# Layer 2: the first four heads from masked whole q and k in fp32, q and k parts sent once, FFN rows quantised and turned in later heads

### What is the reference?

```python
# layer 2: 16 heads of 8 features, relative places for keys and values
q, k, v = split(xn @ w_attn)                       # each (B, 16, T, 8)
rel = tril(idx[:, None] - idx[None, :])
att = q @ k.T * scale + einsum('bhtd,tsd->bhts', q, embk[rel])
att = softmax(where(causal, att, -inf))
y   = att @ v + einsum('bhts,tsd->bhtd', att, embv[rel])
s   = y @ w_proj
# its FFN: rows quantised to FP4 in blocks of 16, hidden width 352
h = silu(fp4(xn) @ fp4(w_gate).T) * (fp4(xn) @ fp4(w_up).T)
g = fp4(h) @ fp4(w_down).T
x = x + s * silu(g)
# layer 3: 16 heads, q and k through latents and rope, then a causal softmax, and a top-2 of 8 experts FFN
```

### What does the change do?

A part of q or k is sent once, and the loads repeat it: three loads a chunk for q and three for k. In layer 2 the first four heads no longer use the parts: q is masked to the rows of one head (`q_head`), all 128 rows of k in fp32 stand against it, and the places are laid out for every head (`place_all`), so the scores of head 0 need no transfer of q or k. The items of head 0 are woven between the gate and up products, whose banks are moved to `pT` and `pY`, and k's second and third part are made between them. The hidden rows are quantised at two steps a head in heads 1 to 12, and turned in heads 13, 14 and 15, where `by_places` has ended. TensorE's order behind the last item is written out. Layer 3 sends and loads its parts in the new way.

```diff
+Q_RUNS = ((0, 0, 0, 3), (3, 1, 0, 2), (5, 2, 0, 1))
+K_RUNS = ((0, 0, 1, 3), (3, 0, 1, 2), (5, 0, 0, 1))
+TERM_LOADS = len(Q_RUNS) + len(K_RUNS)
+def send_part(eng, dram, parts, j, sem):
     whole = dram[:, :]
-    for j in which:
-        eng.wait_ge(*made[j])
-        for n, of in enumerate(TERMS):
-            if of[side] == j:
-                dst = bass.AP(whole.tensor, whole.offset + n * HD * HN * S, [[S, HN], [HN * S, HD], [1, S]])
-                eng.dma_start(dst, parts[:, j, :]).then_inc(sem, 16)
-def load_terms(eng, dst, dram, chunk, sem):
+    dst = bass.AP(whole.tensor, whole.offset + j * HD * HN * S, [[S, HN], [HN * S, HD], [1, S]])
+    eng.dma_start(dst, parts[:, j, :]).then_inc(sem, 16)
+def load_run(eng, dst, dram, run, chunk, sem):
+    n, part, step, count = run
     heads = slice(chunk * CHUNK, (chunk + 1) * CHUNK)
-    src = dram[:, chunk * CHUNK * S:(chunk + 1) * CHUNK * S]
-    eng.dma_start(dst[0:KR6, heads, :].rearrange("r h t -> r (h t)"), src).then_inc(sem, 16)
+    whole = dram[:, :]
+    src = bass.AP(whole.tensor, whole.offset + part * HD * HN * S + chunk * CHUNK * S, [[step * HD * HN * S, count], [HN * S, HD], [1, CHUNK * S]])
+    eng.dma_start(dst[n * HD:(n + count) * HD, heads, :].rearrange("r h t -> r (h t)"), src).then_inc(sem, 16)
+def load_terms(eng, qs, q_dram, ks, k_dram, chunk, sem):
+    for run in Q_RUNS:
+        load_run(eng, qs, q_dram, run, chunk, sem)
+    for run in K_RUNS:
+        load_run(eng, ks, k_dram, run, chunk, sem)
...
+    WHOLE = 4
...
+        q_fourth = m.sb("q_fourth", [P, S])
+        q_head = lambda h: hidT[:, h, :] if h < HC4 else q_fourth[:, :]
...
-        gate_bank = lambda t: (pS[:, 0, :], pS[:, 1, :], pS[:, 2, :], pA[:, :])[t]
-        up_bank = lambda t: (pT[:, 1, :], pY[:, :], pT[:, 0, :], pT[:, 2, :])[t]
+        gate_bank = lambda t: (pT[:, 1, :], pT[:, 2, :])[t % 2]
+        up_bank = lambda t: (pY[:, :], pT[:, 0, :])[t % 2]
...
-        NORM_FROM, NORM_AT = 1, 9
-        HIDDEN_AT, DOWN_AT = [NT * h + 2 for h in (10, 11, 12)], [NT * h + 2 for h in (13, 14)] + [ITEMS - 3, ITEMS - 1]
+        NORM_FROM, NORM_AT = 1, 13
+        HIDDEN_AT, DOWN_AT = [NT * h + 1 for h in (13, 14, 15)], range(ITEMS - 1, ITEMS + 3)
...
                 def read_rel(h):
                     sp.dma_start(band[:, h % 3, :, :], skewed(band_dram, h)).then_inc(band_read[h % SLOTS].sem, 16)
-                send_terms(sp, q_dram, qp, (q_first.at(1), q_split.at(1), q_split.at(2)), 0, q_sent)
+                def send_q(j):
...
+                send_q(0)
                 send_rel(0)
+                send_k(0)
+                read_rel(0)
                 send_rel(1)
-                sp.wait_ge(q_sent, 16 * TERM_ROWS)
-                load_terms(sp, qs, q_dram, 0, terms_read[0])
-                sp.wait_ge(k_sent, 16 * TERM_ROWS)
-                load_terms(sp, ks, k_dram, 0, terms_read[0])
-                read_rel(0)
+                send_q(1)
+                send_q(2)
+                read_rel(1)
                 send_rel(2)
-                read_rel(1)
-                load_terms(sp, qs, q_dram, 1, terms_read[1])
-                load_terms(sp, ks, k_dram, 1, terms_read[1])
+                read_q(1)
+                send_k(1)
+                send_k(2)
                 for turn in range(HN + 2):
                     if turn + LEAD < HN:
                         send_rel(turn + LEAD)
                         send_band(turn - 1)
                     if turn + LEAD - 1 < HN:
                         read_rel(turn + LEAD - 1)
-                    if turn in (1, 3):
-                        load_terms(sp, qs, q_dram, turn // 2 + 2, terms_read[turn // 2 + 2])
-                        load_terms(sp, ks, k_dram, turn // 2 + 2, terms_read[turn // 2 + 2])
+                    if turn in (0, 3, 7):
+                        read_k((0, 3, 7).index(turn) + 1)
+                    if turn in (2, 6):
+                        read_q((2, 6).index(turn) + 2)
                     if 0 <= turn - 2 < HN:
                         read_band(turn - 2)
                 for dst, src in weights3:
                 pool.memset(half[:, :], -0.5).then_inc(pool_set, 1)
                 pool.memset(eps[:, :], EPS).then_inc(pool_set, 1)
...
+                for h in range(1, WHOLE):
+                    pool.tensor_scalar(q_head(h), qf[:, :], first_heads[:, h:h + 1], None, ALU.mult).then_inc(head_made.sem, 1)
...
-                for step, _ in enumerate(quantise(dve, Chain(dve, quantising), q4, xn[:, :, :].rearrange("p t d -> p (t d)"), xq[:, :], NT * D)):
-                    if step == 6:
-                        dve.wait_ge(*q_first.at(1))
-                        split_rest(dve, link, qf[:, :], [qp[:, j, :] for j in range(3)], rest_q[:, :], q_split)
-                        dve.wait_ge(*k_first.at(1))
-                        split_rest(dve, link, kf[:, :], [kp[:, j, :] for j in range(3)], rest_k[:, :], k_split)
+                dve.wait_ge(pool_set, 3)
+                for _ in quantise(dve, Chain(dve, quantising), q4, xn[:, :, :].rearrange("p t d -> p (t d)"), xq[:, :], NT * D):
+                    pass
                 dve.sem_inc(xq_made.sem, 1)
...
-                for t in range(NT):
+                dve.wait_ge(*q_first.at(1))
+                dve.wait_ge(*q_kept.at(1))
+                split_rest(dve, link, qf[:, :], [qp[:, j, :] for j in range(3)], rest_q[:, :], q_split)
+                def inner(t):
                     if t:
                         dve.wait_ge(*hid_made.at(t))
                     dve.wait_ge(*gate_tanh.at(t + 1))
                     link.then(dve.scalar_tensor_tensor(act_in[:, :], th[:, t % 2, :], 1.0, gate_bank(t)[:, 0:HID4], ALU.add, ALU.mult))
                     dve.scalar_tensor_tensor(hid[:, t * HID4:(t + 1) * HID4], act_in[:, :], 0.5, up_bank(t)[:, 0:HID4], ALU.mult, ALU.mult).then_inc(hid_made.sem, 1)
-                dve.wait_ge(*hid_made.at(NT))
...
+                dve.wait_ge(*k_first.at(1))
+                for n in range(NT):
+                    inner(n)
+                    if n < SB:
+                        lowest(n)
+                    if n == 0:
+                        link.then(dve.tensor_tensor(rest_k[:, :], kf[:, :], kp[:, 0, :], ALU.subtract))
+                        dve.tensor_copy(kp[:, 1, :], rest_k[:, :]).then_inc(k_split.sem, 1)
+                    if n == 1:
+                        dve.wait_ge(*k_split.at(1))
+                        dve.tensor_tensor(kp[:, 2, :], rest_k[:, :], kp[:, 1, :], ALU.subtract).then_inc(k_split.sem, 1)
...
-                    if n % NT and NORM_FROM * NT <= n < NORM_AT * NT:
+                    if n % 2 == 1 and NORM_FROM * NT <= n < NORM_AT * NT:
...
+                act.activation(q_head(0), pS[:, 1, :], ACT.Copy, scale=first_heads[:, 0:1]).then_inc(head_made.sem, 1)
+                act.copy(qp[:, 0, :], pS[:, 1, :]).then_inc(q_first.sem, 1)
+                act.copy(qf[:, :], pS[:, 1, :]).then_inc(q_kept.sem, 1)
+                keep_places(0)
                 act.wait_ge(*proj_ready.at(2))
...
+                for n in range(SB):
+                    gate_in(n + 1)
+                    exps(n)
                 for n in range(ITEMS + NT * LAG + 1):
                     if n % NT == 0 and n // NT + LEAD < HN:
...
-                    for c, n in enumerate(HIDDEN_AT):
-                        if h == n // NT + LEAD + 1:
-                            pe.wait_ge(*hidT_kept.at(c + 1))
...
                         cut = slice(t * P, (t + 1) * P)
-                        if h < LEAD:
-                            last = pe.matmul(pA[:, cut], qf[:, cut], place_wide[:, h, :], start=True, stop=True)
+                        if h < WHOLE:
+                            last = pe.matmul(pA[:, cut], q_head(h)[:, cut], place_all[:, :], start=True, stop=True)
                         else:
                             last = pe.matmul(pA[:, cut], qs[:, h, cut], places[:, :], start=True, stop=True)
...
+                def scores(n):
+                    h, t, k = n // NT, n % NT, k_of(n)
+                    if n >= SB:
+                        pe.wait_ge(*exp_made.at(n - SB + 1))
+                    elif n == 0:
+                        pe.wait_ge(*k_kept.at(1))
+                    elif n == 1:
                         pe.wait_ge(*q_kept.at(1))
-                        pe.wait_ge(wide_spread, 16 * LEAD)
-                        by_places(0)
-                    out = pT[:, 0, t * P:(t + 1) * P]
-                    pe.matmul(out, xnT[:, t * P:(t + 1) * P], wqkv[:, 2 * D:3 * D], start=True, stop=False)
-                    last = pe.matmul(out, ones[:, :], last_v[:, :], start=False, stop=True)
-                last.then_inc(proj_ready.sem, 1)
+                    if h >= WHOLE:
+                        if n % (NT * CHUNK) == 0:
+                            pe.wait_ge(k_read[h // CHUNK], 16 * len(K_RUNS))
+                        q, k_rows = qs[:, h, t * P:k], ks[:, h, 0:k]
+                    else:
```

(165 more changed lines are left out.)

92 lines of the change are left out of this document (40 added, 52 removed).

### What does the profiler show before the change?

The page is one execution under the profiler, slowest core; times in us unless marked ns, Lnnn a source line. Parts: engine busy times, 40 slices in busy tenths (PEclk is TensorE's granted clock), DMA queues, the critical chain, the costliest instruction groups (busy, mean ns, idle before and its releaser), DMA issues. The chain is left out here.

```text
span 487.6 us, 8584 instructions; the slowest of 8 cores (481.2 to 487.6 us)
## 1 busy us (share of the span) xinstructions
PE 422.8 (87%) x2958; PEld 300.7 (62%) x2958; DVE 322.2 (66%) x806; ACT 263.3 (54%) x663; POOL 70.4 (14%) x138
## 2 busy tenths in 40 slices
PE   2799999999999979989696868869847999999994
PEld 1466756776779557988373646547634566777543
DVE  1579898999874745787655899847424657672117
ACT  3455767686665556664234666877513622215770
POOL 2113334235222102230430000000001000000000
PEclk9999999999999989999559899999978999999998
DMA  5976000000000290000359899999576660000000
GB/s 119 249 176 172 25 22 3 22 24 22 1 23 23 51 262 12 1 0 1 70 158 234 217 247 292 238 256 230 131 215 219 200 114 1 1 1 6 1 0 23
DMA packets 66904, 49.53 MB, mean 102 GB/s; under 512 B 7271, under 2 KB 62619, under 8 KB 66715
## 3 DMA queue, kind: packets, MB, share of 16 engines
q1 hardware_dynamic: 65806, 48.19, 38.5%
q10 hardware_dynamic: 864, 0.79, 0.6%
q0 software_dynamic: 192, 0.01, 0.0%
HBM read 30.81 MB, written 18.09 MB: 100 GB/s over the span
## 5 line engine op out<-in xcount | busy, mean ns | idle before, releaser
L1766 ACT ACTIVATE c_prob<-c_pS,c_low 128x128 f32<-128x128 f32 (+1 forms) x64 | 35.0, 547 | 20.9 <-DVE c_low L1670 20.8
L2270 ACT ACTIVATE d_hid<-d_pX 128x512 f32<-128x512 f32 x32 | 18.9, 598 | 44.3 <-PE d_pX L2340 44.3
L1883 PE MATMUL c_pT<-c_ident,c_prob 128*128 128x128 f32 x160 | 29.6, 285 | 4.4 <-ACT c_probT L1773 3.6
L2340 PE MATMUL d_pX<-d_xnT,wup 128*128 128x512 f32 x64 | 31.7, 608 | 1.0 <-ACT d_hid L2270 1.0
L2351 PE MATMUL d_pX<-d_wdown,d_hid 128*128 128x128 f32 x224 | 29.6, 279 | 0.0
L1026 PE MATMUL a_pG<-a_projected,a_wg 128*128 128x512 f32 x48 | 26.0, 623 | 3.5 <-DVE a_act_in L532 3.5
L2351 PEld LDWEIGHTS d_pX<-d_wdown,d_hid 128*128 128x128 f32 x224 | 27.0, 192 | 1.9 <-issue 1.0
L2289 ACT ACTIVATE d_probT<-d_pX 128x512 f32<-128x512 f32 (+1 forms) x48 | 20.9, 569 | 8.4 <-PE d_pX L2384 5.0
L757 ACT ACTIVATE a_prob<-a_pS,a_low 128x128 f32<-128x128 f32 (+3 forms) x32 | 16.9, 527 | 15.5 <-DVE a_low L544 15.5
L1033 PE MATMUL a_pU<-a_projected,a_wu 128*128 128x512 f32 x48 | 24.7, 597 | 0.1
L2193 DVE TENSOR_REDUCE d_low<-d_pY 128x1 f32<-128x256 f32 (+3 forms) x42 | 19.6, 486 | 7.6 <-PE d_pY L2328 7.5
(11 more groups left out here) (450 smaller groups left out, 1130.0 us busy)
## 6 DMA issues: line engine op xcount, KB each, us to landing
band_dram<-c_prob SPq DMA_DIRECT2D x32, 192.0 KB, 3.5
c_rel<-rel_dram SPq DMA_DIRECT2D x26, 192.0 KB, 4.6
rel_dram<-c_by_place SPq DMA_DIRECT2D x16, 256.0 KB, 3.8
c_band<-band_dram SPq DMA_DIRECT2D x16, 256.0 KB, 4.9
x_all<-x SPq DMA_DIRECT2D x8, 256.0 KB, 6.0
rel_dram<-a_beside SPq DMA_DIRECT2D x8, 256.0 KB, 4.2
ln_rows<-a_ln SPq DMA_DIRECT2D x8, 256.0 KB, 2.4
wup<-L_upT SPq DMA_DIRECT2D x8, 256.0 KB, 6.5
```

The source lines that it names most:

```text
L1766: act.activation(prob[:, h % 3, at_prob(n):at_prob(n) + k_of(n)], pS[:, n % SB, 0:k_of(n)], ACT.Exp, bias=low[:, n:n + 1], scale=-1.0, acc ...
L1883: last = pe.transpose(pT[:, bank_of["item", n], u * P:(u + 1) * P], prob[:, n // NT % 3, at_prob(n) + u * P:at_prob(n) + (u + 1) * P], ide ...
L2270: act.activation(hid[:, e % 2, c, :], up_bank(n), ACT.Gelu).then_inc(hid_made.sem, 1)
L2340: pe.matmul(up_bank(n), wup[:, e, c * P:(c + 1) * P], xnT[:, :], start=True, stop=True).then_inc(up_ready.sem, 1)
```

### What were the times without the change?

| | us |
|---|---|
| median of 3 executions | 491.05 (489.14 to 491.27) |
| the profiled execution | 489.86 |
| its span on the slowest core | 487.6 (481.2 to 487.6 over the cores) |
| layer 2, first instruction to its last sum | 234.5 to 365.7 |
| first and last `lowest` of layer 2 | 264.67 and 346.26 |
| VectorE busy, 280 to 290 and 320 to 330 | 9.65 and 4.35 of 10 |
| ScalarE busy, the same stretches | 6.26 and 7.22 of 10 |
| TensorE busy, the same stretches | 6.90 and 7.17 of 10 |
| granted clock, 234.5 to 264.2, 270 to 280, then to 360 | 0.61, 0.93, 1.00 |
| DMA share, 280 to 290 and 290 to 300 | 1.00 and 1.12 |

### What was expected?

Layer 2 was limited by its prologue, nearly full VectorE in heads 1 to 8 and waits at the hidden rows' turns; layer 3 by k's transfers. Gains of 2, 4, 6 and 3.5 less 2.5 made 13, less 3: 481.0 us, range 475 to 488.

### Did it help?

About level: a run takes 0.49% less time than it did.

The changed kernel takes 488.1 us (median of 21 executions) against 490.37 us for the kernel before (21, taken with them): a ratio of 0.9951, with a 95% interval of 0.993 to 0.9972. It is 2.4 us faster, where 10 us were forecast; 488.1 lies just above the upper end of the range.

The account below looks back on a forecast made before the run.

Parts of the forecast that it names:

- the FFN part: Layer 2: quantising at two steps a head instead of three saves 4 us, and ending the waits behind a turn 6 us.
- layer 3: Chain through the sending and load of k's parts: half the sends let the load begin about 3.5 us earlier, all gained.
- The prologue: Start of layer 2: items start some 7 us earlier, but the first item of head 1 only 2 us earlier.
- The fp32 scores of heads 1 to 3: Layer 2: more TensorE passes than bf16 fill the engine; 0.8 us a head, 2.5 us, taken back.
- fewer quantising steps a head: Layer 2: steps fall from three a head to two; 0.5 us a head over eight heads, 4 us.
- the waits behind a turn: Layer 2, from the hidden rows' turns on: three waits of 2.1 us fall away as by_places has ended by head 13; 6 us.
- a way to come out slower: First heads: fp32 scores at a lowered clock and many small loads ahead of rel stretch them; about 494 us, chance 0.06.
- a faster pace that presses the transfers: Heads 4 to 12: transfers already fill the queues and a faster pace presses them harder; 3 us taken back.

### Why was the prediction wrong?

The prediction had the direction right and gave 10 us where 2.4 us came. The main cause is a term that it put at nothing, the new form of the loads of q and k: with the old sends and loads put back in layer 2 the kernel was 6.4 (±2.0) us faster. Two terms were also too large, the FFN part (10 us, 5.6 measured) and layer 3 (3.5 us, no gain seen). The steps:

**The prologue, 2 us.** Head 0 was to start far earlier and head 1 only 2 us earlier, since the FFN products still have to pass. Measured: head 1 at 263.9 us in place of 266.7, so 2.8 us. Right, though head 0 with its interleaved work takes 11.5 us, and in it TensorE waits 2.4 to 4.4 us for q's first loads. With the old loads head 1 started at 262.5 us, so the new form took part of this term too.

**The fp32 scores of heads 1 to 3.** Heads 1 to 4 were to gain from the quantising and lose a little more by fp32. They take 15.3 us in place of 15.1, where the two terms (1.5 us of gain, 2.5 us of loss) make 1 us. Near enough, but no run measures the two apart.

**The FFN part, 4 us from fewer quantising steps a head and 6 us from the waits behind a turn of the FFN's hidden rows.** The waits are 2.1 us each ahead of `by_places`, and they are gone, but they were two on every core (4.2 us) and not three. The value was too high by itself: with this part alone in the kernel before, the device time fell by 5.6 us (ratio 0.9885) and not 10. The fewer quantising steps were sized about right: heads 1 to 9 became 3.4 us shorter. Heads 9 to 15, where the waits had been, became 2.1 us shorter and not 6, as VectorE now waited 4.4 to 8.3 us a core for the reads of the relative part, at most 2.0 us before. And from head 15 to the end of layer 2 it took 1.7 us more, a price that the prediction left out: the down products had moved behind the last items, and VectorE had one wait of 4.6 us there for transposes in their midst, 2.3 us before. The DMA share had stood near 1.0 before the change, where the waits for the relative part were small. A wait that is removed shows the next one.

**The missing term: the new loads of q and k.** The prediction counted the parts' new way only as fewer sends. It named the many small loads only as a way to come out slower, in the first heads, and set nothing on them in its sum. They went from one of 48 rows to three of 24, 16 and 8 for each of q and k in a chunk; 3 us were taken back for a faster pace that presses the transfers. This is the main cause of the small result. With the old sends and loads put back in layer 2 and all the rest of the change kept, the kernel took 483.0 us beside 491.5 for the kernel before, a ratio of 0.9821: 8.8 us faster, 6.4 us better than the whole change, and within the range that was forecast. That the time comes near the forecast so is in part luck, since the FFN part and layer 3 stay over-priced in it. The loss sits where the loads are: heads 4 to 5 went from 5.6 to 7.2 us and heads 8 to 9 from 5.6 to 8.0 us, and VectorE waited 8.1 to 16.0 us a core for relative parts, where it had waited at most 2.0 us. With the old form it still waited 5.3 to 12.0 us, so not all of this wait is the loads'. With the loads of the last two chunks left out, bytes and all, heads 8 to 10 took 9.5 us in place of 14.2.

This also says why nothing clear of the noise was left of the FFN part inside the change: undone there, the ratio was 0.9957 beside 0.9951, 0.3 (±1.9) us. Those heads already went at the transfers' pace: with the bytes of the band, the probabilities that go through DRAM, cut to a quarter in as many DMAs, the kernel was 9.9 us faster than the changed one (0.9749).

Two things make the loads dear, and the runs show both but not their shares. One is the number: layer 2 has 18 of them in place of 8 before and of 6 with the old form put back, and in SyncE's in-order stream three take 1.1 to 2.5 us of issue ahead of the next sends and reads. Cutting the old load of 48 rows into three of 16 brought the ratio from 0.9821 to 0.9886. The other is the shape. The source of q's first two loads in a chunk begins with a dimension of 3 or 2, the copies of a part, and 8 rows stand under it; its third begins with 8 rows, and k's three with 24, 16 and 8, as its parts lie one behind the other. Three loads that begin with 16 rows gave 0.9886 against 0.9951 for as many in the changed form, 3.2 (±2.4) us, and that with six more sends. Six loads of 8 rows, twice as many, were not slower (1.1 ±1.5 us faster), and TensorE's wait for q's first loads fell from 2.4 to 4.4 us to at most 1.8 us.

The Trainium skill, "DMA: Bandwidth & Descriptors", in its section "Rules for kernel authors", says that a transfer's outermost size sets how many of the 16 DMA engines take part, and names a leading broadcast of c copies, which "confines the whole DMA to at most c engines". By that rule q's loads would be on at most 3, 2 and 8 engines. The trace agrees: q's three loads bring 16 semaphore updates, k's three 38 and a load of 48 rows 16, which comes out with 3, 2 and 8 engines for q's, 12, 16 and 8 for k's and 16 for the old load. So the shape is a matter of q's loads. It does not explain the stretch of 3 us behind k's loads in which the engines moved some 100 GB/s with other transfers outstanding: the kernel before has one of 2 us at about 110 GB/s, and what causes them stays open.

The same page and section of the Trainium skill say that issuing from several engines saves issue time only, as all transfers run on the same 16 engines. The run is in keeping with it and does not prove it: with 15 of the loads issued by GpSimd the kernel was 2.6 (±1.9) us faster than the changed one, less than the 6.4 us of the old form, and the slow head moved to where GpSimd issued them (heads 7 to 8, 7.3 us).

**Layer 3, 3.5 us.** The chain that ended last ran through the load of k's parts, 4.99 us, and its length was taken for its price. No gain shows: TensorE had waited 0.30 us ahead of its first score, because expert products filled the time, and after the change it doesn't wait at all. No run changed layer 3 alone. From the end of layer 2 the cores took 121.1 to 125.7 us before and 121.7 to 125.8 us after. The price of a link in a chain is the idle time ahead of the instruction that it releases.

### What carries over to other kernels?

Where the DMA share of a stage is near 1, count each transfer of a change by its number, its outermost size and its place in the issuing queue, and not by bytes alone: loading the same bytes in three pieces of this form cost 6.4 us even with six sends fewer. Bytes count too, as the quarter of the band shows. Put a large dimension outermost rather than the repeats. Ask where work that is moved out of the way will stand, and what waits for it there. Price a link of the chain by the wait that it ends, count such waits in the rows, and price a compute wait by what the next releaser behind it will be.

### What did the runs show that was not expected?

The loads' form reaches transfers that have nothing to do with q and k. On the slowest cores the median time from issue to landing in the heads' stretch (262 to 345) went from 3.5 to 5.4 us for the sends of the band and from 3.9 to 6.8 us for the sends of the relative part, while the bytes of the stretch fell from 19.99 to 19.00 MB. Not every core shows it: on the two that end first after the change (6 and 7) the sends of the band take 4.0 and 3.8 us, after 3.6 and 4.0 before. The two slowest cores, before and then after:

```profile
band_dram<-c_prob SPq DMA_DIRECT2D x30, 192.0 KB, 3.5
...
rel_dram<-c_by_place SPq DMA_DIRECT2D x13, 256.0 KB, 3.9
```

```profile
band_dram<-c_prob SPq DMA_DIRECT2D x30, 192.0 KB, 5.4
...
rel_dram<-c_by_place SPq DMA_DIRECT2D x12, 256.0 KB, 6.8
```

The DMA engines' busy share over 280 to 330 tells nothing of it: the queue's share is 102.1% in the kernel before at 258 GB/s and 99.5% in the changed one at 244 GB/s (their slowest cores).
